# Graph attention in float32: the output turned by VectorE and moved through DRAM, and the normalised input moved the same way

### What does this kernel compute?

```python
h = jnp.maximum(_layernorm(x, axis=-1), 0.0)
q, k, v = (split_heads(h @ W + b) for W, b in ((Wq, bq), (Wk, bk), (Wv, bv)))
scores = einsum('bhqd,bhkd->bhqk', q, k) / sqrt(32) + beta * adj
scores = where(adj > 0, scores, -9e15)
out = einsum('bhqk,bhkd->bhqd', softmax(scores), v)
return x + out.transpose(0, 2, 1, 3).reshape(64, 128, 384)
```

### What does the change do?

For samples 0 to 57, VectorE's copy of the transposed output becomes a transposition in blocks of 32 by 32. One DMA writes the blocks to DRAM, four DMAs read them back, one for each block of partitions, and VectorE's quotient reads the result from SBUF in the slot after. TensorE's three transposes of the output are left out for these samples; samples 58 to 63 keep them. The heads are assigned to blocks in another order in the product with v. The normalised input is written by VectorE in the order of its blocks, and for each pair of samples one write to DRAM and four reads take the place of the 16 DMAs. TensorE's second part of the transposed probabilities waits for `outT_stored`, not for `normalised`. SyncE issues the write of y as the last thing of its slot.

```diff
+    FIRST_F = B - GROUP - 2
+                self.W = self.O and not self.F
+                before = 0 <= 4 * (n - 1) + s - 3 < FIRST_F
+                self.moved, self.turned = [1] * before, [0] * (self.F and self.O and not self.L)
...
+            def write_rows(pair):
+                sp.dma_start(xhat_rows[pair, :, :], xhat_blocks[:, pair * HC * RUN:(pair + 1) * HC * RUN]).then_inc(rows_written[pair], 16)
+            def read_blocks(pair):
+                at = pair * HC * RUN
+                for c in range(HC):
+                    came = xhat_rows[pair, :, c * RUN:(c + 1) * RUN].rearrange("(r p) n -> p r n", r=HC)
+                    goes = xhat_moved[c * HD:(c + 1) * HD, at:at + HC * RUN].rearrange("p (r n) -> p r n", r=HC)
+                    sp.dma_start(goes, came).then_inc(blocks_moved[pair], 16)
...
             def slot(z):
+                if z.W:
+                    sp.wait_ge(outT_stored, z.o + 1)
+                    sp.dma_start(out_rows[z.s % 2, :, :], out_blocks[:, :]).then_inc(out_rows_written, 16)
...
+                if z.W:
+                    sp.wait_ge(out_rows_written, 16 * (z.o + 1))
+                    for b in range(HC):
+                        came = out_rows[z.s % 2, :, b * THREE:(b + 1) * THREE].rearrange("(j p) n -> p j n", j=HC)
+                        goes = out_moved[b * HD:(b + 1) * HD, z.s % 2, :].rearrange("p (j n) -> p j n", j=HC)
+                        sp.dma_start(goes, came).then_inc(out_blocks_moved[z.s % 2], 16)
+                for d in z.moved + z.turned:
+                    sp.wait_ge(y_ready, z.o + 1 - d)
+                    sp.dma_start(out[bass.ds(z.o - d, 1), :, :].rearrange("b t d -> t (b d)"),
+                                 y[:, (z.s - d) % 2, :]).then_inc(out_written[(z.s - d) % 2], 16)
...
             def store_outT(z):
                 dve.wait_ge(pv_done, z.o + 1)
+                if z.W:
+                    if started(z.o):
+                        dve.wait_ge(out_rows_written, 16 * z.o)
+                    nc.vector.transpose(out_blocks[:, :].rearrange("p (b m d) -> p m b d", b=HC, m=KC),
+                                        outT_ps.rearrange("p (m b e) -> p m b e", m=KC, b=HC)).then_inc(outT_stored, 1)
+                    return
...
+            def quotient(z, d):
+                dve.wait_ge(rinv_ready, z.o + 1 - d)
+                half = (z.s - d) % 2
+                if d in z.moved:
+                    dve.wait_ge(out_blocks_moved[half], 16 * HC * (z.written(d) + 1))
+                    came = out_moved[:, half, :]
+                else:
+                    dve.wait_ge(out_in_psum, z.o - FIRST_F + 1)
+                    came = out_ps
...
-                        h = m * HC + j
+                        h = j * KC + m if z.W else m * HC + j
...
-                    pe.wait_ge(normalised, z.e)
+                    pe.wait_ge(outT_stored, z.e)
...
                 if z.E:
                     transpose_probs(z, 0)
-                if z.O:
-                    transpose_out(z)
                 if z.P:
                     for part in STRETCH_1[z.s]:
                         project(z, *part)
```

More of the change, by code:

```diff
@@ L102, in gnn_attention @@
         xhat = sb("xhat", [P, GROUP, D])
-        xhat_moved = sb("xhat_moved", [P, GROUP, D])
+        RUN = 2 * KC * HD
+        xhat_blocks = sb("xhat_blocks", [P, 2 * HC * RUN])
+        xhat_rows = nc.dram_tensor("xhat_rows", [2, P, HC * RUN], F32, kind="Internal").ap()
+        xhat_moved = sb("xhat_moved", [P, 2 * HC * RUN])
         hT = sb("hT", [P, 2, D])
@@ L115, in gnn_attention @@
         rowsum = sb("rowsum", [P, 2, HEADS])
-        rinv = sb("rinv", [P, HEADS])
+        rinv = sb("rinv", [P, 2, HEADS])
         probsT = sb("probsT", [P, KC, HC * N])
         outT = sb("outT", [P, D])
+        THREE = KC * HD
+        out_blocks = sb("out_blocks", [P, D])
+        out_rows = nc.dram_tensor("out_rows", [2, P, D], F32, kind="Internal").ap()
+        out_moved = sb("out_moved", [P, 2, D])
         y = sb("y", [P, 2, D])
@@ L145, in gnn_attention @@
         xhat_ready, hT_in_psum = sem("xhat_ready"), sem("hT_in_psum")
+        rows_written = [sem(f"rows_written{i}") for i in range(2)]
         blocks_moved, hT_ready = [sem(f"blocks_moved{i}") for i in range(2)], sem("hT_ready")
@@ L160, in gnn_attention @@
         pv_done, outT_stored, out_in_psum = sem("pv_done"), sem("outT_stored"), sem("out_in_psum")
+        out_rows_written, out_blocks_moved = sem("out_rows_written"), [sem(f"out_blocks_moved{i}") for i in range(2)]
         rinv_ready, normalised, y_ready = sem("rinv_ready"), sem("normalised"), sem("y_ready")
@@ L237, in ring, with written @@
                 return ((self.i + half) % (RING // 2)) * (2 * GROUP * D) + (low * GROUP + s) * D
+            def written(self, d):
+                return 4 * self.i + (2 * (self.off - 1) + (self.s - 2 - d) // 2)
             def place(self, q):
@@ L265, in started, with blocks_of @@
             return not isinstance(count, int) or count > 0
+        def blocks_of(tile, s):
+            pair = tile[:, s // 2 * HC * RUN:(s // 2 + 1) * HC * RUN]
+            return pair.rearrange("p (c s k e) -> p s c k e", c=HC, s=2, k=KC)[:, s % 2, :, :, :]
         def hT_bank(z):
@@ L321, in _ @@
             load_weights(2, wv, 0, D, w_loaded[2])
[L323 to L330, removed]
-            def slot(z):
[L333 to L341, removed]
+            def write_rows(pair):
[6 more added lines that the diff above has]
+                    sp.dma_start(goes, came).then_inc(blocks_moved[pair], 16)
+            def slot(z):
+                if z.W:
+                    sp.wait_ge(outT_stored, z.o + 1)
+                    sp.dma_start(out_rows[z.s % 2, :, :], out_blocks[:, :]).then_inc(out_rows_written, 16)
                 if z.T and z.s == 0:
@@ L356, in slot @@
                         sp.wait_ge(xhat_ready, order(z.count(2)) + 1)
-                        move_blocks(z.s // 2, (0, 1))
+                        write_rows(z.s // 2)
                     if z.s == 2:
-                        move_blocks(0, (2, 3))
+                        sp.wait_ge(rows_written[0], 16 * z.groups(0))
+                        read_blocks(0)
                 if z.M and z.s == 0:
-                    move_blocks(1, (2, 3))
+                    sp.wait_ge(rows_written[1], 16 * z.groups(-1))
+                    read_blocks(1)
+                if z.W:
[8 more added lines that the diff above has]
+                                 y[:, (z.s - d) % 2, :]).then_inc(out_written[(z.s - d) % 2], 16)
+                if z.L:
+                    for m in range(KC):
+                        sp.wait_ge(third_ready, m + 1)
+                        sp.dma_start(out[z.o, :, m * P:(m + 1) * P], y[:, z.s % 2, m * P:(m + 1) * P]).then_inc(out_written[z.s % 2], 16)
             slots(sp, slot)
@@ L402, in slot @@
                     weights_low(KC + z.s)
[L403 to L406, removed]
+                for d in z.moved + z.turned:
+                    back = z.s - 2 - d
+                    at = z.ring(-1, back) if back >= 0 else z.ring(-2, GROUP + back)
+                    pool.wait_ge(normalised, z.o + 1 - d)
+                    nc.gpsimd.tensor_tensor(y[:, z.s % 2 ^ d, :], y[:, z.s % 2 ^ d, :], x_ring[:, bass.ds(at, D)], ALU.add).then_inc(y_ready, 1)
                 for q in z.stats:
@@ L528, in normalise @@
                     dve.wait_ge(hT_in_psum, q - 3)
-                nc.vector.tensor_scalar(xhat[:, s % GROUP, :], x_ring[:, bass.ds(at, D)], meanvar[:, s, 0:1],
+                if isinstance(q, int) and q < 3 * GROUP:
+                    goes, came = xhat[:, s % GROUP, :], x_ring[:, bass.ds(at, D)]
+                else:
+                    goes, came = blocks_of(xhat_blocks, s % GROUP), x_ring[:, bass.ds(at, D)].rearrange("p (k c e) -> p c k e", k=KC, c=HC)
+                nc.vector.tensor_scalar(goes, came, meanvar[:, s, 0:1],
                                         rstd[:, s:s + 1], ALU.subtract, ALU.mult).then_inc(xhat_ready, 1)
@@ L533, in transpose_blocks @@
                 if z.s % 2 == 0:
-                    dve.wait_ge(blocks_moved[z.s // 2], 256 * z.groups(-1))
-                nc.vector.transpose(hT[:, z.s % 2, :], xhat_moved[:, z.s, :]).then_inc(hT_ready, 1)
+                    dve.wait_ge(blocks_moved[z.s // 2], 16 * HC * z.groups(-1))
+                nc.vector.transpose(hT[:, z.s % 2, :].rearrange("p (k r e) -> p r k e", k=KC, r=HC), blocks_of(xhat_moved, z.s)).then_inc(hT_ready, 1)
             def low_part(z):
@@ L575, in store_outT @@
                 dve.wait_ge(pv_done, z.o + 1)
-                if started(z.o):
-                    dve.wait_ge(out_in_psum, z.o)
+                if z.W:
[4 more added lines that the diff above has]
+                    return
+                if z.o > FIRST_F:
+                    dve.wait_ge(out_in_psum, z.o - FIRST_F)
                 nc.vector.tensor_copy(outT[:, :], outT_ps).then_inc(outT_stored, 1)
```

(38 more changed lines are left out.)

### What did one profiled run look like?

One profiled execution on the slowest core, in us unless ns is written; L12 is line 12 of the kernel. 1 busy time (PEld: TensorE's weight loads), 2 busy tenths in 40 slices (PEclk: granted clock), 3 DMA queues, 4 the chain that ended last, 5 costly groups with the idle time before them and its releaser, 6 DMA issues.

```text
span 553.0 us, 17721 instructions
## 1 busy us (share of the span) xinstructions
PE 540.3 (98%) x5568; PEld 458.2 (83%) x5568; DVE 450.9 (82%) x2285; ACT 462.6 (84%) x1856; POOL 126.9 (23%) x204
## 2 busy tenths in 40 slices
PE   8989999999999999999999999999999999999985
PEld 8768888888888888888888888888888888888874
DVE  5788888888888888888888888888889877766797
ACT  3458899888889888889988888988888988888884
POOL 4422212212212221221221221222222121111021
PEclk9999999999999999999999999999999999999998
DMA  7521152242424224242332424233342322000011
GB/s 222 187 78 38 37 130 56 71 102 70 109 41 127 53 59 113 67 97 56 99 76 64 109 51 116 53 74 92 73 111 46 72 52 71 15 31 30 16 45 46
DMA packets 115720, 42.23 MB, mean 76 GB/s; under 512 B 89168, under 2 KB 115664, under 8 KB 115664
## 3 DMA queue, kind: packets, MB, share of 16 engines
q1 hardware_dynamic: 115664, 41.59, 29.8%
HBM read 18.75 MB, written 12.58 MB: 57 GB/s over the span
## 4 chain that ended last, share of the span: by engine, by line
PE 90%; DVE 2%; issue 1%; DVEq 0%
PE G_ps L737 34%; PE S_ps L806 18%; PE PT_ps L790 16%; PE S_ps L757 9%; PE PT_ps L772 9%; PE PT_ps L796 4%; DVE probsT L620 1%; DVE probs L595 0%; PE G_ps L790 0%; DVE outT L578 0%; PE S_ps L816 0%; DVE y L640 0%; PE S_ps L832 0%; DVE qk L571 0%; DVE h_lo L540 0%
## 5 line engine op out<-in xcount | busy, mean ns | idle before, releaser
L435 ACT ACTIVATE probs<-probs,negmax 128x128 f32<-128x128 f32 x768 | 298.0, 397 | 0.2 <-DVE rinv L584 0.2
L595 DVE CUSTOM_DVE_ANT_0 probs<-S_ps,bias 128x128 f32<-128x128 f32 x768 | 164.3, 284 | 3.3 <-PE S_ps L757 3.3
L435 ACT ACTIVATION_READ_ACCUMULATOR probs<-probs,negmax 128x1 f32 x768 | 150.2, 196 | 0.0
L406 POOL TENSOR_TENSOR y<-y,x_ring 128x384 f32<-128x384 f32 x63 | 63.5, 1007 | 352.1 <-DVE y L607 352.1
L737 PE MATMUL G_ps<-h_hi,w_hi 128*128 128x512 f32 x288 | 117.7, 409 | 0.1
L737 PE MATMUL G_ps<-h_hi,w_lo 128*128 128x512 f32 x288 | 117.5, 408 | 0.0
L737 PE MATMUL G_ps<-h_lo,w_hi 128*128 128x512 f32 x288 | 116.1, 403 | 0.0
L443 ACT COPY probsT<-PT_ps 128x512 f32<-128x512 f32 x181 | 100.1, 585 | 13.8 <-PE PT_ps L790 13.1
L790 PE MATMUL PT_ps<-ident,probs 128*128 128x128 f32 x728 | 103.6, 277 | 0.0
L790 PEld LDWEIGHTS PT_ps<-ident,probs 128*128 128x128 f32 x728 | 82.1, 141 | 9.5 <-issue 1.0
L465 ACT ACTIVATE h_hi<-hT 128x384 fp32r<-128x384 f32 x52 | 27.3, 526 | 47.2 <-PE S_ps L806 47.2
(11 more groups left out here) (54 smaller groups left out, 679.1 us busy)
## 6 DMA issues: line engine op xcount, KB each, us to landing
out_dram<-y SPq DMA_DIRECT2D x63, 192.0 KB, 1.9
x_ring<-in_x_dram SPq DMA_DIRECT2D x15, 768.0 KB, 5.4
xhat_moved<-xhat SPq DMA_DIRECT2D x416, 24.0 KB, 1.9
adj_in<-in_adj_dram SPq DMA_DIRECT2D x16, 256.0 KB, 3.0
x_ring<-in_x_dram SPq DMA_DIRECT2D x4, 192.0 KB, 3.4
w_raw<-in_L_gnn_Wk_dram SPq DMA_DIRECT2D x1, 576.0 KB, 9.4
w_raw<-in_L_gnn_Wv_dram SPq DMA_DIRECT2D x1, 576.0 KB, 10.0
w_raw<-in_L_gnn_Wq_dram SPq DMA_DIRECT2D x1, 384.0 KB, 5.0
```

Source lines behind the costliest of these rows:

```text
L406: nc.gpsimd.tensor_tensor(y[:, z.s % 2, :], y[:, z.s % 2, :], x_ring[:, bass.ds(at, D)], ALU.add).then_inc(y_ready, 1)
L435: last = nc.scalar.activation(p, p, ACT.Exp, bias=negmax[:, e, j * KC + m:j * KC + m + 1], scale=TURN, accum_out=rowsum[:, e, m * HC + j:m ...
L595: last = nc.vector.tensor_tensor_reduce(probs[:, a, j, m, :], S_ps[:, j, m * N:(m + 1) * N], bias[(z.par + 1) % 2][:, z.s, :], 1.0, LARGES ...
```

### How long did it take before?

| | before |
|---|---|
| time, median of 3 | 554.02 us |
| profiled execution: its own time | 554.84 us |
| profiled execution: span | 553.0 us |
| PE busy | 540.3 us (98%) |
| PEld busy | 458.2 us (83%) |
| DVE busy | 450.9 us (82%) |
| ACT busy | 462.6 us (84%) |
| POOL busy | 126.9 us (23%) |
| granted TensorE clock, mean | 0.997 of full speed |
| DMA packets, MB | 115720, 42.23 MB |

### What happened to the run time?

Change in run time: -3.4%.

The kernel after takes 535.08 us (median of 4 runs, 534.92 to 535.34) and the kernel before 553.99 us beside it: 18.9 us less. The ratio is 0.9656, with a 95% interval of 0.9645 to 0.9668.

A forecast was written before the change was run, and what follows sets the result against it. The prediction took TensorE to bound the kernel, with 90% of the chain of waits. It summed 554.0 - 19.1 (transposes removed) + 1 (two quotients at the changeover) = 536 us, range 531 to 549.

The forecast's parts named there:

- The sum: TensorE's three output transposes, gone in 58 of 64 samples: 58 x 0.33 = 19.1 us removed, all on the path.
- The bound: TensorE bounds the kernel: 90% of the chain of waits, busy all 240 us from 200 to 440 us.
- The step without a price: Ahead of the second part of the probabilities, the wait for the quotient turns into an earlier one; no size given.
- 6 to 8 us: Output's way through DRAM: two DMA trips with five issues, within some 11 us from blocks ready to the next slot's quotient.
- The prediction's way to a slower kernel: Late reads make VectorE's quotient hold up v and next scores: 58 x 0.4 - 19 = +4 us, 558 us; slower: 0.12.
- The term taken back: At the changeover to the last group, two quotients cost 1 us of the gain.
- ScalarE and VectorE followed the shorter slot as foreseen: Idle time per slot, ScalarE some 0.9 us and VectorE 1.3, exceeds 0.33 us, so both should follow a shorter slot.

### Why was the prediction right, and which of its steps missed?

**The main cause.** TensorE bounds the kernel, and for 58 of 64 samples it no longer transposes the output. With three transposes that nobody reads put back in the changed kernel it took 554.36 us, as before the change (553.96 us beside it). The gain comes in full only because the PSUM bank that held the output is released by VectorE's transposition out of it, and no longer by the quotient. With the transposes removed from the old kernel, the output left unturned, and the bank still held until the quotient, it took 546.38 us; with the quotient reading VectorE's copy instead and the bank free at that copy it took 535.19 us, against 535.08 us for the change.

**The sum.** The prediction took 58 x 0.33 us = 19.1 us off the path, from the start of the first weight load for the output's transposes to the start of the next projection's. Measured: 18.9 us, and a slot went from 8.17 to 7.85 us. Taking the distance between starts was the right reading: one such transpose is shown as 273 ns busy, and three of them as 3 x 273 = 819 ns, but pipelined they cost the stream 330 ns. The Trainium skill's page "TensorE: Matmul & The Clock Gate", section "Part 4: PE-mode transpose", gives about 275 ns for one in a kernel's context. This trace agrees with that as a duration (273 ns). By it the sum would have been 58 x 3 x 0.275 = 48 us, an estimate that the measurement rules out.

**The bound.** The prediction read that TensorE was the limit from its share of the chain of waits (90%) and from a window in which it was busy without a gap. Its busy share is 98% before and after, though 19 us of work left. The Trainium skill's page "Perfetto Trace Analysis", section "Identifying the Most-Contended Engine", holds that matmul busy time is no good measure of how near TensorE is to its limit, since matmuls are pipelined. The runs agree: where the bank was held until the quotient, TensorE lost 11 us and still showed 238.85 us busy in a window of 240, while its weight loads fell to 194.58 us from 201.91 in the changed kernel.

**The step without a price.** The prediction said of the wait ahead of the second part of the probabilities only that it turns into an earlier one, and gave it no term. It is worth 10.9 us: with that late wait put back, and nothing else, the changed kernel took 545.95 us. In one slot before the change, whose quotient ended at 303.75 us (303.19 + 0.56), the trace shows the last matmul of v and then the transposes behind the wait (start, duration, engine, line, operation, tiles, count):

```profile
303.85 0.34 PE L806 MATMUL S_ps<-w_hi,h_lo 128*128 128x384 f32 x1
303.87 0.95 PEld L790 LDWEIGHTS PT_ps<-ident,probs 128*128 128x128 f32 x8
304.02 1.03 PE L790 MATMUL PT_ps<-ident,probs 128*128 128x128 f32 x8
```

The first transpose began 0.27 us after the quotient's end. Where the wait did bind, with the late wait put back, it began 0.15 us after it (299.10 to 299.25). So the wait was hidden by 0.12 us only. Take 0.33 us of work away ahead of it, and by this reckoning 0.21 us of it comes to light in each slot; measured were 0.19. The total was right since the change itself moves the wait. The sum's unspoken condition was that no hidden wait comes to light, and it hadn't been checked against the time that was being removed.

**The part that was left out.** The prediction had no step on the new way of the normalised input. Alone in the old kernel it made 553.67 us, nothing. But with the output's way through DRAM and the 16 small DMAs per pair as before, the kernel took 598.88 us, 44.9 us slower than before the change: SyncE's issues hold 70% of the chain, eight of them cost it 5.2 us of each slot, and the reads of the output come too late for the quotient. So this part is what makes the room on SyncE. The prediction allowed "6 to 8 us" for the write to DRAM and the reads back, in some 11 us up to the quotient. That held for the whole change only; there VectorE did not stand idle for the blocks. In a slot with the 768 KB load of x the write was issued at 288.61 us, the last of the four reads by 293.09, and such a read took 2.1 us to landing (median), so the two trips took under 7 us; the quotient began at 299.89. The longest landing of such a read was 5.3 us, so at least 1.5 us were left there. The prediction's way to a slower kernel was that late reads hold up VectorE's quotient, by 0.4 us a slot beyond the gain, at 558 us. In the change it did not come about. Where reads did come late, with the small DMAs kept, a slot took 8.92 us, 0.75 us more than the 8.17 before the change, so the mechanism exists and the price was low for that case.

**The term taken back.** The prediction took 1 us back for the two quotients in one slot where the last group begins. That was too much: 19.1 less the measured 18.9 leaves 0.2 us for it and everything else. In the last 43 us, which hold this slot, TensorE was idle for 7.8 us after the change and 7.6 before. No run isolated the term. ScalarE and VectorE followed the shorter slot as foreseen. ScalarE's idle time from 200 to 440 us fell from 27.1 to 19.2 us, and no new wait of TensorE for either shows.

### What carries over to other kernels?

Work on the engine that bounds is worth the distance between the starts of its neighbours, not its shown duration; and before such work is removed, look for a wait that it hides, and compare its margin with what is removed (here 0.12 us of margin against 0.33 us removed, and 10.9 us at stake). Take the margin down to where the wait would bind, with the time that passes from release to first work; the bare 0.27 us between the two would have foretold a loss of 0.06 us a slot, a third of the measured one. Free a PSUM bank at the first copy out of it, even if the result is finished later. Before transfers are added, add up the issues of the queue over a slot: the same transfers cost nothing where the queue had gaps and 63.8 us where it had none.

### What did the runs show of the hardware?

The time of an issue on SyncE went with the form of the transfer, and not with its bytes: 0.61 us for a move of 24 KB in pieces of 128 bytes between partitions of SBUF; 0.34 us for a write of 192 or 384 KB with one row for each partition; 0.43 us for a read of 48 KB in pieces of 384 bytes or of 96 KB in pieces of 768 bytes (medians). The Trainium skill's page "DMA: Bandwidth & Descriptors", section "Issuing engines are not separate DMA queues", holds that the sequencer's time to start a DMA is usually small beside the DMA. Here 0.61 us stands beside 1.9 us to landing, and eight of them filled 5.2 of the 8.17 us of a slot before the change; in the kernel that had them beside the output's transfers (598.88 us) the issues set the time.

Each half of a trip through DRAM took about as long to land as a move within SBUF: 1.9 us for the write of 192 KB and 2.1 us for a read of 48 KB, against 1.9 us for the 24 KB moves. The change raised what the DMA engines moved from 42 to 75 MB, with no loss that can be measured.

VectorE's block transposition straight out of PSUM took 583 ns, 26 ns more than the plain copy of the same tile (557 ns). The one from SBUF, of the normalised input, fell from 571 to 536 ns. The new order of its tiles is not the reason: with the new order alone in the old kernel it took 569 ns, and with the old order beside the output's new way 536 ns. It was shorter in those kernels where the output's block transposition, and not the copy, stood directly ahead of it on VectorE; why, no run shows. The normalisation took the same before and after (medians 444 and 440 ns). Neither was on the path.
